# One core, 32 batches of gated cross attention and a routed expert layer: a remainder masked on another engine, a hand-written order for the last two batches, first loads on two queues

### What is the reference?

```python
# x: (32, 112, 256), ctx: (32, 375, 256); 32 batches of 112 tokens
xn = layernorm(x)
qp, kp, vp = relu(xn @ Wq + bq), relu(ctx @ Wk + bk), relu(ctx @ Wv + bv)
logits = relu(qp @ kp.T) / sqrt(256) + mask
x = x + tanh(g_xattn) * relu(logits @ vp)
hs = layernorm(x)
Q, K, V = hs @ q_w + q_b, hs @ k_w + k_b, hs @ v_w + v_b      # 16 heads of 8
ao = softmax(Q @ K.T / sqrt(8)) @ V                            # per head
mla = ao @ o_w + o_b
probs = softmax(mla @ router_w + router_b)                     # 8 experts
w, e = top_k(probs, 2); w = w / (w.sum() + 1e-8)
moe = sum over the two chosen experts of w * (gelu(mla @ w1[e] + b1[e]) @ w2[e] + b2[e])
x = x + tanh(g_ffn) * (hs + 0.3 * moe)
```

### Which lines change?

Six things change.

1. kx_lo, the masked remainder, is made by GpSimd instead of ScalarE, behind the row scatters of batch i-4.
2. On ScalarE the normalised x (xn) of the next batch stands ahead of k_hi and q_hi.
3. `pipeline` ends after iteration 31. What was left of the last two batches, the folds and the tables stands in an order of its own on each engine (W, X, Y, Z are batches 28 to 31). The folds stand between the steps of batches 30 and 31; the product for b1's second half and four of the experts' folds use other PSUM banks (`W1F_AT`). For the last batch kx_hi is made by GpSimd too.
4. ScalarE writes the padding tiles ahead of its last two copies of folded weights, runs one Gelu on a column of constants (`warm`), and stages w1f for the first four tiles itself. SP loads the first eight tiles without staging between them.
5. Nine of the first loads are issued by ScalarE, and batch 1 is loaded ahead of the remaining weights. tanh of the gates comes behind the first ctx_hi.
6. GpSimd starts when four early things are ready instead of six, and VectorE splits wk and wv behind the first batch's layer-norm statistics.

```diff
 # SP
-                (bv, A["bv"].partition_broadcast(128)), (gates[:], A["gates"]), (bk[:], A["bk"]),
+            load_batch(1, 1)
             for t, src in rest:
                 nc.sync.dma_start(t, src).then_inc(s_w, 16)
-            load_batch(1, 1)
...
-                if not (isinstance(t, int) and t < WR):
-                    sp.wait_ge(s_h1, t - WR + 1)
+                sp.wait_ge(s_h1, t - WR + 1)
...
-            for k in range(AHEAD):
+            for k in range(XR):
                 load_tile(k, k)
-            sp.wait_ge(s_w1f_sb, E)
-            for k in range(AHEAD, XR):
-                load_tile(k, k)
-                stage_expert(k - AHEAD, k - AHEAD)
 # pipeline
-            for i in range(hi, B + LAST):
+            for i in range(hi, B):
 # PE, behind the pipeline
+            def weight_fold(e, d):
+                last = mm(W1F_AT[e], owT[:, d, :], w1[:, e, d, :], start=d == 0, stop=d == DC - 1)
+                if d == DC - 1:
+                    last.then_inc(s_w1f, 1)
...
+            pe.wait_ge(s_exp1, B)
+            last_transposes(1).then_inc(s_T1, 1)
+            pe.wait_ge(s_avT_sb, Y + 1)
+            last_values(Z)
+            weight_fold(2, 0)
+            last_turn(Z)
+            weight_fold(2, 1)
...
+            pe.wait_ge(s_run, B - 1)
+            last_prefix(Z).then_inc(s_rt, 1)
+            for e in (6, 7):
+                weight_fold(e, 0)
+                weight_fold(e, 1)
 # ACT
-            act.wait_ge(s_first, 16 * N_FIRST)
-            a(tanh_g[:], gates[:], ACT.Tanh).then_inc(s_tanh, 1)
+            for t, src, done in others:          # nine loads
+                nc.scalar.dma_start(t, src).then_inc(done, 16)
...
-                if live(1):
-                    act.wait_ge(s_k_lo, b(1) + 1)
-                    for j in range(SH):
-                        last = a(kx_lo[:, j, :], k_lo[:], ACT.Copy, scale=con[:, C_SELQ + j:C_SELQ + j + 1])
-                    last.then_inc(s_kx_lo, 1)
...
+            a(warm[:], eps[:], ACT.Gelu)
             act.wait_ge(s_table, 2)
-            act.wait_ge(s_bias, 6)
+            act.wait_ge(s_w1f_sb, E)
+            for t in range(WR):
+                e = act.value_load(table_e[0:1, t:t + 1], min_val=0, max_val=E - 1)
+                nc.scalar.dma_start(w1s[:, t:t + 1, :], w1f[:, bass.ds(e, 1), :]).then_inc(s_w1s[t], 16)
+            act.wait_ge(s_b1T, 1)
 # POOL
-            pool.wait_ge(s_early, EARLY)
+            pool.wait_ge(s_early, EARLY - 2)
...
+                if live(1):
+                    n0 = held(pool, b(1) + 1)
+                    n1 = held(pool, pos(b(1)))
+                    pool.wait_ge(s_started, 1)
+                    pool.wait_ge(s_s, n1)
+                    pool.wait_ge(s_k_lo, n0)
+                    for j in range(SH):
+                        last = g.tensor_scalar(kx_lo[:, j, :], k_lo[:], con[:, C_SELQ + j:C_SELQ + j + 1], None, ALU.mult)
+                    last.then_inc(s_kx_lo, 1)
```

More of the change, by code:

```diff
@@ L780, in _, with last_scores @@
-            pipeline(pe, iteration)
+            pipeline(pe, iteration)
+            W, X, Y, Z = B - 4, B - 3, B - 2, B - 1
+            def last_scores(b):
+                pe.wait_ge(s_pT0, b)
+                pe.wait_ge(s_pT1, b)
+                pe.wait_ge(s_q_hi, b + 1)
+                pe.wait_ge(s_q_lo, b + 1)
+                pe.wait_ge(s_kx_hi, b + 1)
+                for k, (q, x) in enumerate(((q_hi, kx_hi), (q_lo, kx_hi), (q_hi, kx_lo))):
+                    if k == 2:
+                        pe.wait_ge(s_kx_lo, b + 1)
+                    for g in range(SH):
+                        st = slice(32 * g, 32 * (g + 1))
+                        last = mm(sc4[0:S, g, 0:SH * S], q[st, :], x[st, :, :].rearrange("p j s -> p (j s)"),
+                                  start=k == 0, stop=k == 2)
+                last.then_inc(s_s, 1)
@@ new lines, in last_turn, with last_aoT @@
+            def last_turn(b):
+                pe.wait_ge(s_avT_sb, b + 1)
+                pe.wait_ge(s_route, route(b - 1, R_LG))
+                pe.wait_ge(s_run, b - 1)
+                for c in range(2):
+                    last = nc.tensor.transpose(pa[0:S, 1, c * 128:(c + 1) * 128], avT[:, c * S:(c + 1) * S], ident)
+                last.then_inc(s_avq, 1)
+            def last_aoT(b):
+                pe.wait_ge(s_ao, b + 1)
+                nc.tensor.transpose(pm[1][:, 0:S], ao[:, b % 2, :, :].rearrange("p h d -> p (h d)"),
+                                    ident[0:S, 0:S]).then_inc(s_aoT, 1)
@@ new lines, in _ @@
+            last_scores(Y)
+            pe.wait_ge(s_qpT, B)
+            pe.wait_ge(s_vx, Y + 1)
+            pe.wait_ge(s_hs, B)
+            for d in range(DC):
+                last = nc.tensor.transpose(pm[0][:, d * S:(d + 1) * S], hs[:, Z % 2, d * 128:(d + 1) * 128], ident[0:S, 0:S])
+            last.then_inc(s_hsT, 1)
+            pe.wait_ge(s_att, B)
+            last_aoT(X)
+            pe.wait_ge(s_vp_a, B)
+            pe.wait_ge(s_avT_sb, X + 1)
+            pe.wait_ge(s_experts, 16 * 6)
@@ new lines, in _ @@
+            last_router(Z)
+            weight_fold(3, 1)
+            for e in (4, 5):
+                weight_fold(e, 0)
[3 more added lines that the diff above has]
+            for e in (6, 7):
+                weight_fold(e, 0)
+                weight_fold(e, 1)
+            pe.wait_ge(s_w1f_sb, 4)
+            for r in range(2):
+                for f in range(FC):
+                    last = nc.tensor.transpose(sc4[:, r, f * 128:(f + 1) * 128], b1r[:, r, f * 128:(f + 1) * 128], ident)
@@ L783, in _ @@
+            last.then_inc(s_bias, 1)
             pe.wait_ge(s_table, 2)
+            pe.wait_ge(s_b1T, 1)
             pe.wait_ge(s_run, B)
@@ L928, in _ @@
+            last_pT(1, Y)
+            last_avT(Y)
+            folded(0)
+            last_exp(0, Z)
+            last_aoT(Y)
+            last_pT(0, Z)
+            last_exp(1, Z)
+            folded(1)
+            last_route(Y)
+            last_pT(1, Z)
+            last_avT(Z)
+            last_aoT(Z)
+            folded(2)
+            last_route(Z)
+            for e in (3, 4, 5):
+                folded(e)
             act.wait_ge(s_zidx, 1)
@@ L1324, in _ @@
             tile_pipeline(pool, tiles)
-N_FIRST = 5
+N_FIRST = 2
 N_REST = 13
```

354 lines of the change are left out of this document (283 added, 71 removed).

### Where does the old version spend its time?

One profiled execution on the slowest core, in us unless ns is written; L12 is line 12 of the kernel. 1 busy time (PEld: TensorE's weight loads), 2 busy tenths in 40 slices (PEclk: granted clock), 3 DMA queues, 4 the chain that ended last, 5 costly groups with the idle time before them and its releaser, 6 DMA issues.

```text
span 800.9 us, 19853 instructions
## 1 busy us (share of the span) xinstructions
PE 684.8 (85%) x5701; PEld 588.6 (73%) x5702; DVE 474.7 (59%) x1551; ACT 441.6 (55%) x1160; POOL 306.0 (38%) x451
## 2 busy tenths in 40 slices
PE   2899999999999999999999999683899999999900
PEld 2888888888888888878878886441777787878800
DVE  4267787777777777777777776542233333333356
ACT  2477877777767777776777775431433333333300
POOL 2243454454454445545545443121122332332300
PEclk9999999999999999999999999767899999999965
DMA  5365311111110110111111100002344434344379
GB/s 168 130 211 182 123 51 32 37 55 31 37 56 31 37 55 31 36 44 42 34 34 55 31 18 8 6 13 58 129 141 138 151 138 140 134 148 142 122 233 317
DMA packets 50883, 71.65 MB, mean 89 GB/s; under 512 B 7588, under 2 KB 29986, under 8 KB 50722
## 3 DMA queue, kind: packets, MB, share of 16 engines
q1 hardware_dynamic: 34866, 46.27, 18.0%
q10 hardware_dynamic: 10912, 13.90, 5.1%
q0 software_dynamic: 5072, 11.08, 4.2%
HBM read 39.43 MB, written 16.19 MB: 69 GB/s over the span
## 4 chain that ended last, share of the span: by engine, by line
PE 68%; DMA 12%; issue 6%; ACT 5%; SPq 4%; DVE 3%; ACTq 0%; POOL 0%; POOLq 0%; DVEq 0%
PE pa L559 9%; PE sc L812 6%; PE pm L693 6%; PE pm L724 5%; DMA w<-w 5%; PE pm L519 4%; DMA y_d<-vp,kpT 4%; PE pm L701 4%; PE sc L650 4%; PE pa L745 3%; PE pa L799 3%; PE sc L536 3%; DMA pT<-y_d 3%; PE pa L623 3%; PE pa L625 3%
## 5 line engine op out<-in xcount | busy, mean ns | idle before, releaser
L944 ACT ACTIVATE pT<-pa,b1T 128x128 f32<-128x128 f32 x252 | 71.7, 368 | 122.6 <-PE pa L799 122.6
L812 PE MATMUL sc<-w,pT 128*128 x504 | 122.4, 386 | 1.2 <-issue 0.5
L1320 POOL DMA_INDIRECT y_d<-vp,kpT x63 | 61.6, 978 | 158.8 <-DVE vp L1226 154.7
L812 PEld LDWEIGHTS sc<-w,pT 128*128 128x128 f32 x504 | 90.7, 190 | 16.2 <-issue 4.1
L1221 DVE TENSOR_TENSOR vp<-sc,b 128x256 f32<-128x256 f32 x63 | 26.8, 425 | 102.8 <-PE sc L812 102.8
L799 PEld LDWEIGHTS pa<-pT,w 128*128 128x128 f32 x504 | 64.8, 195 | 30.9 <-issue 18.4
L1303 POOL DMA_INDIRECT rows_d<-row,slots x64 | 63.4, 991 | 58.9 <-issue 37.3
L799 PE MATMUL pa<-pT,w 128*128 128x128 f32 x504 | 70.9, 285 | 17.3 <-DMA w<-w 16.9
L1013 DVE TENSOR_REDUCE mx<-sc 112x8 f32<-112x896 f32 x64 | 69.4, 1084 | 5.4 <-PE sc L536 5.3
L1020 DVE TENSOR_TENSOR pT<-sc,mx 112x896 f32<-112x896 f32 x64 | 69.9, 1092 | 3.3
L650 PE MATMUL sc<-con,pT 112*112 112x112 f32 x512 | 61.9, 265 | 2.5 <-ACT pT L852 2.5
(11 more groups left out here) (188 smaller groups left out, 1659.6 us busy)
## 6 DMA issues: line engine op xcount, KB each, us to landing
w<-w SPq DMA_DIRECT2D x63, 256.0 KB, 2.4
ctx_in<-in_ctx SPq DMA_DIRECT2D x32, 375.0 KB, 3.2
w<-in_w ACTq DMA_DIRECT2D x4, 2048.0 KB, 10.6
kpT<-rows_d SPq DMA_DIRECT2D x63, 65.0 KB, 1.9
xs<-in_x SPq DMA_DIRECT2D x32, 112.0 KB, 2.0
pT<-y_d SPq DMA_DIRECT2D x8, 448.0 KB, 6.1
out<-xb ACTq DMA_DIRECT2D x16, 224.0 KB, 6.0
vp<-y_d SPq DMA_DIRECT2D x4, 448.0 KB, 5.6
```

The lines of the kernel that those rows point to most:

```text
L812: last = mm(pt[:, v1, 0:D], hT[:, v1, f, :], w2[:, bass.ds(e, 1), f, :].rearrange("p o f -> p (o f)"), start=f == 0, stop=f == FC - 1)
L944: last = a(hT[:, v, f, :], pa[:, v, f * TILE:(f + 1) * TILE], ACT.Gelu, bias=b1T[:, bass.ds(e, 1), f:f + 1].rearrange("p o f -> p (o f)"))
```

### How fast was the old version?

| | us |
|---|---|
| median of three runs | 801.23 |
| the profiled execution | 803.11 |
| its span, first to last instruction | 800.9 |
| PE busy | 684.8 (85%) |
| DVE busy | 474.7 (59%) |
| ACT busy | 441.6 (55%) |
| POOL busy | 306.0 (38%) |

### What did the forecast say?

TensorE was taken to bound the 32 batches, so only its gaps could be won. 17.1 + 10.4 + 3.0 + 13.3 + 11.3 + 1.3 - 3 = 53.4 us off 803.11, set to the median, gave 748; range 739 to 770.

### Did it help?

Run time went down by 6.5%.

The changed kernel took **749.03 us** (median of four runs, 748.29 to 750.42), the kernel before 801.23. The ratio is 0.9349, 95% interval 0.9333 to 0.9365. The profiled execution took 749.41 us with a span of 747.2, against 803.11 and 800.9.

A forecast was written before the change was run, and what follows sets the result against it.

The forecast's parts named there:

- Term 1, xn: Loop: xn ahead of k_hi and q_hi starts its transpose 0.57 us earlier in 30 iterations, 17.1 us gained.
- Term 2, kx_lo: Loop: kx_lo off ScalarE lets avT's transpose start 0.36 us earlier in 29 iterations, 10.4 us gained.
- Masks on GpSimd: Loop: four masks of 0.55 us, 2.2 in all, cost 0 to 0.1 us an iteration, covered up to 3.4.
- VectorE and GpSimd: Loop: neither is held for a whole instruction; rival that they shut each other out, 765 us, chance 0.10.
- Term 3, the start: Start: ctx_lo, without its wait for wv_lo, starts at 7.0 instead of 10.00; 3.0 us gained, 1.3 to 4.3.
- ScalarE first issues nine loads, 9 x 0.47: Start: the nine issues take 4.2 us from about 0.7, ahead of ScalarE's table load and ctx_hi.
- hidden: Start: wk and wv split in 2.1 us before xnT is copied at about 11, so at no cost.
- Term 4, hs to place: Tail: folds fill gaps, last counts 28.9 us after 497.0, place of batch 31 comes 13.3 us earlier.
- Term 4, the clock: Tail: full clock supposed, 3 us taken off; rival that it stays at its lower level, 758 us, chance 0.13.
- Term 4, place to first product: After the tail: first expert product 10.8 us after place instead of 22.1, 11.3 us gained.
- the row loads of SP run beside it and end about 0.4 later: Place to first expert product: SP's row loads overlap the 10.4 us weights' chain, ending about 0.4 us later.
- The Gelu table, 1.3: Expert stage: its load (1.28 us) no longer stands between first expert product and Gelu, 1.3 us gained.

The follow-up runs named there:

- e2: Kernel before with only xn moved ahead of k_hi and q_hi on ScalarE: 795.97 us, ratio 0.9916 to the kernel before.
- e7: Changed kernel with four more, unused masked copies of k_lo on GpSimd in each batch: 790.08 us, ratio 0.9848 to the kernel before.
- e4: Changed kernel with all first loads on SP again, in the old order: 744.23 us, ratio 0.9278 to the kernel before.
- e11: e4 with GpSimd's wait for wk_lo and wv_lo restored: ratio 0.9293 to the kernel before.
- e1: Kernel before with both loop moves, xn earlier and kx_lo on GpSimd, start and tail as before: 765.77 us, ratio 0.9522.
- e10: e4 with GpSimd doing batch 0's vare, rstd and nmr ahead of ctx_lo: ratio 0.9299 to the kernel before.
- e12: e10 with GpSimd's wait for wk_lo and wv_lo put ahead of batch 0's ctx_lo: ratio 0.9310 to the kernel before.
- e5: Changed kernel with six of ScalarE's nine first load issues moved behind the first ctx_hi and tanh: 746.50 us, ratio 0.9299.
- e6: Changed kernel without the Gelu of a constant that loads the table early: 748.85 us, ratio 0.9326 to the kernel before.
- e9: Changed kernel, still with two load queues, but batch 1 loaded last on SP: ratio 0.9336 to the kernel before.

### Why was the prediction right in sum, and where it was wrong?

- **Term 1, xn: right for the pair.** L682 starts 0.77 us behind the transposes, exactly as worked out. The text priced each edit as if alone; e2 shows that this one alone would have given 6.7 of its 17.1 us.
- **Term 2, kx_lo: right, a little low.** L729 came 0.36 us earlier against L514, as forecast. With it went 0.24 us a turn at the loop's branch, a part of a wait that I had seen in the trace and not looked into. Over 28 iterations 26.0 us were forecast and 29.65 came; eleven turns at 0.24 are 2.6 of the 3.6 between.
- **Masks on GpSimd: right.** 0.563 us each over 124, estimated 0.55 by a line through the earlier trace rows; the cover behind them is borne out by e7.
- **VectorE and GpSimd: right outcome, wrong reading.** I took ctx_lo's steady 1.63 to 1.67 us in the earlier trace rows as a sign that nobody is held for as long as an instruction. That row shows only that GpSimd is not held. The trace of before had the answer in the next engine:

```profile
15.77 1.97 DVE L986 SCALAR_TENSOR_TENSOR bv_r<-pT,con 128x256 fp32r<-128x256 f32 x1
15.81 1.65 POOL L1276 TENSOR_TENSOR ctx_lo<-ctx_in,ctx_hi 128x750 fp32r<-128x750 f32 x1 [2.94 <-ACT ctx_hi L841]
```

  bv_r takes 0.48 us where nothing stands beside it (e4). "SBUF — State Buffer" ("SBUF: two separate sides") of the Trainium skill, which I had weighed and put aside, says that whichever of the two starts first has the shared ports for its whole instruction, and that the other is blocked. For the 1.6 us instruction the traces agree that one is held until the other ends: 1.97, 1.22, 2.09 and 1.31 us, each ending 0.07 to 0.29 us behind ctx_lo. It goes the other way too: nmr takes 0.78 us and not 0.27 beside wk_lo and wv_lo. So the engines do not meet only at semaphores, as the description of the core has it. For the 0.56 us masks they show less than that rule would give, 0.1 us on average and 0.26 in the iteration shown above.
- **Term 3, the start: wrong.** The failed step is "ScalarE first issues nine loads, 9 x 0.47". They took 7.4 us, so ctx_lo started at 10.5 and not at 7.0; 1.3 us were lost at the first key product where 3.0 were to be gained. A second step failed with it, the split of wk and wv that was to be "hidden": the 4.78 us from ctx_lo to the key product, taken over from before, became 5.55. The dropped wait by itself is worth 2.4 to 2.9 (e11). A length of an issue that was read while one queue issued was used for two. The start also varies: three other kernels with this start had their first key product at 14.83 to 15.40, so the loss is 0 to 1.3. The first row of the table flatters it: the loop's two moves alone bring batch 2's transpose to 36.38 us (e1), and against that the changed kernel is 1.8 late and e4 3.0 early.
- **Term 4, hs to place: right.** 28.6 us where 28.9 were worked out, with TensorE busy 24.6 (24.9 forecast) and idle 4.0 (4.0). But not all of the gain is the order's: e1, with the old order, has 38.6, so the new order with its clock is worth 10.0. There TensorE was busy 30.3 of 38.6 us at 0.69, and now 24.6 of 28.6 at 1.00 with four more fold products in it.
- **Term 4, the clock: 3 us set aside, none used.** The granted clock was 1.00. It is not safe by much: in e4, with the same tail, it is 0.81 in the first 8.8 us, though TensorE is busy for 8.0 of them, and hs to place takes 30.07. e10 and e12 show the same (30.0 us at 0.94 over the stretch), e7 30.9 at 0.91, and e5, e6, e9 and e11 the 28.5 or 28.6 of the changed kernel at 1.00.
- **Term 4, place to first product: 12.5, forecast 10.8.** The weights' chain came as worked out: their first issue ends 7.8 us after place, 7.9 in the text. The failed step is "the row loads of SP run beside it and end about 0.4 later". The padding starts 1.7 us after place and not 0.7 (494.53 to 496.23), SP waits until it has landed before it loads rows (503.27), and the transpose and its copy stand behind these (1.0 us from 505.96 to 507.00).
- **The Gelu table, 1.3: nothing.** The failed step is reading a load in front of an instruction as a cost, without asking what else stands between the two products (e6).

Forecast too high were the start by 3.5 us, the first expert product by 1.7 and the last row by 2.0, in all 7.2; too low were the loop with the row behind it by 3.8, hs to place by 0.7, and the 3 set aside for the clock, in all 7.5. That these cancel is luck of the sum.

### What carries over to other kernels?

Price two edits on one engine's stream together: an earlier piece is worth only what the next wait behind it lets through, and the second edit may be what pays for the first. Before a load moves to a second queue, look at what stands behind the issues on that engine, and do not take an issue's length from a trace with one queue. When asking whether two engines collide, read the durations of both.
